# Second product over the adjacency matrix: when ScalarE asks for its halves of the first pieces, and in which order VectorE turns tile buffers

### Which function is being tuned?

```python
# first layer
e = concat([p_u * (diag_u * x_u @ W_u) + x_u, p_i * (diag_i * x_i @ W_i) + x_i])
h = adj @ (adj.T @ e)
x = layernorm(x + layernorm(h) * gamma + beta + x)
# second layer
u_intra = tanh([x, t] @ W1 + b1) @ W2 + b2
XB = x @ B.T
u_comm = adj @ XB - sum(adj, axis=1) * XB
out = layernorm(x + u_intra + u_comm)
```

### What was edited?

ScalarE asks for its half of piece 0 ahead of its rounds, and for those of pieces 1, 2 and of 3 and 4 at the end of its rounds 1, 4 and 8. VectorE turns the first six parts (all three `tt` buffers) inside its rounds 10 and 11. The order of the parts becomes buffer by buffer, (0,0), (0,1), (1,0), (1,1), ..., where it was (0,0), (1,0), (2,0), (0,1), (1,1), (2,1), (3,0), (3,1). `wait_slot` waits for the same counts as before for the first pieces.

```diff
-TURNS = [(h, 0) for h in range(TBUF)] + [(h, 1) for h in range(TBUF)] + [(h, c) for h in range(TBUF, TPG) for c in range(PIECES)]
+TURNS = [(h, c) for h in range(TPG) for c in range(PIECES)]
+EARLY = {NG: (0, 2), NG + 1: (2, PIECES * TBUF)}
 FIRST = 5
+FREE_AT = (0, 2, 5, 9, 9)
...
-                eng.wait_ge(p2_done, 2 * (NG * (NB - 1) + (0, 2, 5, 9, 9)[n]))
+                eng.wait_ge(p2_done, 2 * (NG * (NB - 1) + FREE_AT[n]))
...
             copy_yT(NB)
             copy_y(NB)
+            def load_piece(n):
+                wait_slot(act, n)
+                for q in (2, 3):
+                    load_quarter(act, n, q, raw2_act[n])
+            load_piece(0)
             for i in range(ROUNDS):
...
-            for n in range(FIRST):
-                load_piece(n)
+                for n in range(1, FIRST):
+                    if FREE_AT[n] == i + 1:
+                        load_piece(n)
...
+            def turn_piece(m, h, c):
+                v, n = m * TPG + h, m * PIECES + c
+                if c == 0 and v >= TBUF:
+                    dve.wait_ge(tt_read, 2 * (v - TBUF + 1))
+                if h == 0:
+                    piece_in(n)
+                blocks = raw2[:, slot_of(n), :, h * TJ * BLK:(h + 1) * TJ * BLK].rearrange("p b (j c) -> p j b c", c=BLK)
+                rows = slice(c * PROWS, (c + 1) * PROWS)
+                dve.transpose(tt[:, v % TBUF, :, rows].rearrange("p j (b r) -> p j b r", r=BLK), blocks).then_inc(tt_made, 1)
...
+                if i in EARLY:
+                    if i == NG:
+                        dve.wait_ge(p2_done, 2 * NG * NB)
+                    for h, c in TURNS[slice(*EARLY[i])]:
+                        turn_piece(0, h, c)
...
-            dve.wait_ge(p2_done, 2 * NG * NB)
             for m in range(NG2):
-                for h, c in TURNS:
+                for h, c in TURNS[PIECES * TBUF if m == 0 else 0:]:
+                    turn_piece(m, h, c)
```

More of the change, by code:

```diff
@@ L678, in _, with piece_in @@
             wide = [P, G, D]
+            def piece_in(n):
+                if n < FIRST:
+                    dve.wait_ge(raw2_sp[n], 32)
+                    dve.wait_ge(raw2_act[n], 32)
+                else:
+                    dve.wait_ge(raw2_pool[slot_of(n)], 16 * Q * ((n - FIRST) // SLOTS + 1))
+            def turn_piece(m, h, c):
[7 more added lines that the diff above has]
+                dve.transpose(tt[:, v % TBUF, :, rows].rearrange("p j (b r) -> p j b r", r=BLK), blocks).then_inc(tt_made, 1)
             add_h(NB, 0)
```

### Where does the old version spend its time?

The page is one execution under the profiler, slowest core; times in us unless marked ns, Lnnn a source line. Parts: engine busy times, 40 slices in busy tenths (PEclk is TensorE's granted clock), DMA queues, the critical chain, the costliest instruction groups (busy, mean ns, idle before and its releaser), DMA issues.

```text
span 879.6 us, 16372 instructions
## 1 busy us (share of the span) xinstructions
PE 776.2 (88%) x6402; PEld 542.6 (62%) x6402; DVE 430.6 (49%) x491; ACT 207.0 (24%) x405; POOL 414.4 (47%) x642
## 2 busy tenths in 40 slices
PE   5889999999999999999999999537687887878785
PEld 4666777777777777777777767414465555646553
DVE  1233332333323332433323357355888888878882
ACT  1332222232222232322232325501011111111110
POOL 6765254543455353554445226304445546454532
PEclk9999999999999999999999999659799999979998
DMA  8999999999999999999999533159999999999970
GB/s 238 300 332 305 322 307 304 306 302 290 313 283 305 298 316 295 305 293 308 294 298 305 148 125 115 64 208 259 348 386 376 393 391 394 384 341 383 375 298 6
DMA packets 131542, 255.42 MB, mean 290 GB/s; under 512 B 49484, under 2 KB 49588, under 8 KB 131508
## 3 DMA queue, kind: packets, MB, share of 16 engines
q0 software_dynamic: 63680, 134.12, 47.9%
q1 hardware_dynamic: 66112, 114.22, 39.7%
q10 hardware_dynamic: 1716, 6.61, 2.2%
HBM read 253.21 MB, written 1.31 MB: 289 GB/s over the span
## 4 chain that ended last, share of the span: by engine, by line
PE 82%; DVE 8%; DMA 4%; ACT 2%; ACTq 1%; issue 1%; POOL 1%; SPq 0%; POOLq 0%; DVEq 0%
PE ps L944 20%; PE ps L799 20%; PE ps L828 20%; PE ps L784 13%; DVE tt L741 6%; DMA raw<-in_adj_dram 4%; PE ps L810 2%; PE ps L766 1%; PE ps L924 1%; ACTq L249 1%; PE ps L891 1%; ACT Zm L282 1%; PE ps L755 1%; PE ps L904 1%; ACT hT L362 1%
## 5 line engine op out<-in xcount | busy, mean ns | idle before, releaser
L261 POOL DMA_DIRECT2D rawq<-in_adj_dram x320 | 226.0, 714 | 228.7 <-DVE VT L606 222.3
L944 PE MATMUL ps<-tt,Zm 128*64 128x256 f32 x1600 | 210.0, 412 | 66.0 <-DVE tt L741 66.0
L741 DVE STREAM_TRANSPOSE tt<-raw 128x1280 f32<-128x1280 f32 x160 | 228.9, 1483 | 66.0 <-PE ps L944 49.5
L944 PEld LDWEIGHTS ps<-tt,Zm 128*64 128x64 f32 x1600 | 136.4, 148 | 125.6 <-issue 69.7
L799 PE MATMUL ps<-raw,E 128*64 128x256 f32 x1600 | 192.3, 385 | 0.0
L392 ACT COPY AT<-ps 128x1024 f32<-128x1024 f32 x120 | 115.6, 1015 | 287.2 <-PE ps L828 286.8
L799 PEld LDWEIGHTS ps<-raw,E 128*64 128x64 f32 x1600 | 114.7, 139 | 58.4 <-issue 3.2
L613 DVE TENSOR_TENSOR hT<-hT,ps 128x512 f32<-128x512 f32 x60 | 41.2, 687 | 182.0 <-PE ps L828 182.0
L784 PE MATMUL ps<-ident,raw 128*128 128x128 f32 x960 | 117.9, 276 | 0.0
L784 PEld LDWEIGHTS ps<-ident,raw 128*128 128x128 f32 x960 | 103.7, 141 | 21.2 <-issue 20.8
L828 PE MATMUL ps<-AT,y 128*64 128x256 f32 x960 | 116.8, 385 | 0.0
(11 more groups left out here) (84 smaller groups left out, 387.2 us busy)
## 6 DMA issues: line engine op xcount, KB each, us to landing
raw<-in_adj_dram SPq DMA_DIRECT2D x100, 1024.0 KB, 7.7
raw<-in_adj_dram POOLq DMA_DIRECT2D x140, 640.0 KB, 10.8
rawq<-in_adj_dram POOLq DMA_DIRECT2D x320, 128.0 KB, 5.6
raw<-in_adj_dram SPq DMA_DIRECT2D x10, 640.0 KB
raw<-in_adj_dram ACTq DMA_DIRECT2D x10, 640.0 KB
out_dram<-X SPq DMA_DIRECT2D x20, 64.0 KB, 5.3
X<-in_x_dram SPq DMA_DIRECT2D x1, 512.0 KB, 9.6
X<-in_x_dram SPq DMA_DIRECT2D x1, 384.0 KB, 8.0
```

The source lines that it names most:

```text
L261: eng.dma_start(rawq[q * BLK:(q + 1) * BLK, slot, :, :], src).then_inc(rawq_in[slot], 16)
L741: dve.transpose(tt[:, v % TBUF, :, rows].rearrange("p j (b r) -> p j b r", r=BLK), blocks).then_inc(tt_made, 1)
L944: ins = pe.matmul(acc(m)[half:half + D, :], Zm[:, k, :], tt[:, v % TBUF, i, :], start=(k < 2), stop=(k >= SETS - 2))
```

### How fast was the old version?

| what | value |
|---|---|
| PE busy | 776.2 us (88%) |
| DVE busy | 430.6 us (49%) |
| ACT, POOL busy | 207.0 us (24%), 414.4 us (47%) |
| `tt<-raw` on DVE (L741) | 160 turns, 228.9 us, mean 1483 ns; 66.0 us idle before them |
| `ps<-tt,Zm` on PE (L944) | 1600 instructions, 210.0 us; 66.0 us idle before them, for DVE |
| DMA, highest slice of the page | 394 GB/s |
| first request of GpSimd for a later piece | 592.97 us |
| last `ps<-tt,Zm` of the chain ends | 869.9 us |

### What was predicted before the run?

Landing pieces were to bound the steady blocks, at 13.3 us by DMA. Gains of 11 + 6 + 14 = 31 us, and a few more from shorter low-clock stretches, were taken as 35 us: 854 us predicted, range 838 to 870.

### Did it help?

Faster: a run takes 4.2% less time than it did.

The changed kernel takes 850.3 us (median of 4 runs, 845.46 to 852.98) where the kernel before takes 887.18 us (4 runs, 884.38 to 890.05). The ratio is 0.9578, 95% interval 0.9515 to 0.9641. The profiled execution took 852.98 us, its span is 851.3 us.

The account below looks back on a forecast made before the run.

Parts of the forecast that it names:

- 11 us at the start: Between rounds and second product: early requests and turns end TensorE's 14.43 us wait, less some 3 us delay; net 11 us.
- 6 us at the third block: First to third product: ScalarE's half of piece 4 lands before it is wanted; two blocks took 33.7 us; gain 6 us.
- 14 us in the steady blocks: Steady part of the second product: a block goes from 14.0 to about 13.2 us, 17 blocks save some 14 us.
- 4 us of low-clock stretches: Whole kernel: a few more us from shorter low-clock stretches, taking the sum of 31 to 35; a few such stretches remain.
- ScalarE's four requests at the end of round 8: In the rounds: requests cost about 1.3 us each; the four in round 8 delay the last groups by some 3 us.
- six turns into idle time: Within the rounds: six early turns, about 8.6 us at 1.43 us each, fall into VectorE's idle time, so the wait goes.
- TensorE's wait at the block's end: Each steady block's end: TensorE's 2.92 us wait for two turns goes once parts are turned buffer by buffer.
- the 13.2 us of the forecast: Steady part of the second product: predicted time of a block after the change, about 13.2 us from 14.0.
- its own floor of 13.3: Steady part: pieces become the limit, 5.24 MB a block at 394 GB/s is 13.3 us.
- The rival: Second product: short gaps keep TensorE at 1.2 GHz, blocks over 15 us, end near 905 us; slower by over 1%: 0.02.

### Why was the prediction right, and where its terms were off?

The forecast was 854 us in a range of 838 to 870, faster by over 1% with a chance of 0.94; measured were 850.3 us against 887.18. The main cause of the gain is in two parts. Turning buffer by buffer took away a hand-off wait of 2.5 us that stood at every block's end on top of all else, and left the DMA to set the pace, which hides the blocks that TensorE runs partly at its low clock: that order alone took the kernel from 885.1 to 870.0 us. Having ScalarE's halves of the first pieces asked for within the rounds ended the standstill before the second product and at its third block: with the requests and six early turns but the old order the kernel took 864.35 us. Together 15 and 21 us make 36 of the 37 us measured, with an interval of some 5 us on each part.

That the sum came out so near is partly luck. The forecast added up 11 us at the start, 6 us at the third block, 14 us in the steady blocks and 4 us of low-clock stretches to 35 us; the traces show 11.0, 12.0 and 10.0 us for the first three and 0.8 us behind the 20th block, 33.8 us, and the fourth is no term beside the third. One term was half of what it should be, and what the others had too much made up for it.

1. *Start of the second product, 11 us forecast: 11.0 us in the trace, 12 to 13 us in others.* The stretch from ScalarE's copy of `y` to TensorE's first product went from 75.3 to 64.3 us, and TensorE's idle time of 14.43 us before that product went. The cost was put too high: ScalarE's four requests at the end of round 8 were said to delay the last groups by 3 us. They stand in its queue for 2.93 us, and in the three other kernels with early requests ScalarE's last copy of `Z` comes 59.1 to 59.2 us after the copy of `y`, where it came at 57.6 us before: 1.5 us later. In the traced execution of the whole change it comes at 61.1 us, as TensorE's granted clock fell earlier there (eight instructions of the rounds that start 40.2 us after the copy take 1.97 us at a granted clock of 0.50, and 1.10 us at 1.00 in the traces of the other kernels). In those three kernels the first product starts 62.3, 62.4 and 63.5 us after the copy.

2. *The early turns were given a part in this that they don't have.* The forecast put six turns into idle time and said that so the wait goes. With all turns moved back behind the rounds the kernel took 848.49 us (846.94 to 850.0) against 850.3 (845.46 to 852.98), no longer than with them, and TensorE waited 1.09 us for its first buffer. What held VectorE was the piece that had not been asked for; once it is there, two turns are enough for TensorE to start. The early turns bring the first refill request forward by 1.9 us and the second batch by 0.9 us (83.5 us after the copy of `y` against 84.4), and the kernel's time does not show it.

3. *First product to third block, 6 us forecast: 12 us measured (33.7 to 21.7).* The forecast saw that ScalarE's late half of piece 4 held the third block, and took what it cost as 33.7 us less two blocks of 14.0 us. But while pieces are at hand nothing but VectorE and TensorE sets the pace, and in the new order the first two blocks took 11.2 and 10.6 us. With the new order alone the same stretch took 32.2 us, with the early requests and the old order 29.4, with both 21.7: here the two parts help each other by 6 us.

4. *The steady blocks, 14 us forecast: 10 us measured, and not where the forecast put them.* From the third block to the 20th a block took 14.0 us before and 13.4 after, not 13.2. The forecast said that TensorE's wait at the block's end goes. It does not: TensorE is idle for 42.6 us in these 17 blocks before and for 34.1 us after, now for turns that themselves wait for landing pieces. In the kernel before, the wait of 2.50 us came at every block's end whatever the clock:

```profile
817.53 5.93 PE L944 MATMUL ps<-tt,Zm 128*64 128x256 f32 x40 [2.50 <-DVE tt L741]
...
832.07 4.54 PE L944 MATMUL ps<-tt,Zm 128*64 128x256 f32 x40 [2.51 <-DVE tt L741]
...
845.22 4.54 PE L944 MATMUL ps<-tt,Zm 128*64 128x256 f32 x40 [2.51 <-DVE tt L741]
```

Nine of its 17 blocks, with the first two buffers at the high clock, took 13.15 us, which is no longer than the 13.4 us of after. The other eight took 14.5 to 16.1 us, in all 14.6 us more than 17 blocks of 13.15 us. In the kernel after, every block takes 12.9 to 14.0 us. So the 10 us saved here are the price of the low-clock blocks, and not that of the wait: had the clock stayed high, the new order would have gained nothing in this stretch (an estimate: 17 x 13.15 = 223.6 us by the hand-off and 17 x 13.3 = 226 us by the DMA, against the 228.1 us of after). The limit is as forecast. VectorE's waits there are for DMA, the queues move 398 GB/s where 383 stood, and 5.24 MB of pieces and 0.07 MB of output a block at 398 GB/s are 13.3 us; the 13.2 us of the forecast lay below its own floor of 13.3. With half of the bytes left out of the refill the kernel took 806.63 us and a block 11.1 us, so the DMA is the limit, by 2.3 us a block.

5. *Low-clock stretches.* Some remain, as forecast, but they no longer cost; the forecast had put "a few more" microseconds on their getting shorter. In the kernel before, the first two buffers of a block took 4.54 us at the high clock (2.4 GHz) and 5.9 to 7.5 us where the granted clock had fallen for part of them to the low one (1.2 GHz), and a block then took, for instance, 14.5 us (817.53 to 832.07) instead of 13.15 (832.07 to 845.22). In the kernel after, such a block shows in the timeline too:

```profile
804.32 6.22 PE L957 MATMUL ps<-tt,Zm 128*64 128x256 f32 x40 [2.09 <-DVE tt L703]
...
817.68 2.38 PE L957 MATMUL ps<-tt,Zm 128*64 128x256 f32 x20 [1.03 <-DVE tt L703]
...
830.88 2.38 PE L957 MATMUL ps<-tt,Zm 128*64 128x256 f32 x20 [1.93 <-DVE tt L703]
```

The block with the low clock took 13.36 us (804.32 to 817.68) and the next one, at the high clock, 13.20. Over the 17 blocks the six with a low clock took 13.5 us on average and the eleven others 13.4: TensorE has room under the pace of the DMA, and a slow stretch only shortens its next wait. The rival, that spread gaps would keep the clock low for good and end near 905 us, did not come: the granted clock was 0.91 to 0.97 in the windows from 640 to 820 us, before it was 0.89 to 0.97. The Trainium skill (TensorE: Matmul & The Clock Gate, "Part 1: The HAM clock gate") names the same two levels and states that matmuls at the low one start N / 1.2 GHz apart, an estimate of 0.43 us for a pair of 256 columns; this case's trace agrees, as pairs of weight loads in the first product of the stage start 0.42 to 0.43 us apart (587.04, 587.46, 587.89 in the kernel before).

### What carries over to other kernels?

When two engines hand rotating buffers to each other, let the producer finish the buffer that the consumer takes first before it begins the next; an order that spreads over all buffers makes the consumer wait at every turn of the ring for two units of work. Such a wait is paid in full in every block, and each slow stretch of the consumer comes on top of it; where a stream of data sets the pace instead, a slow stretch of the consumer fits into its slack. So compare the new limit with the quick blocks of the old kernel as well as with their average: here the quick blocks had nothing to gain. Ask for the first data of a stage as soon as its memory is free and from a queue that is not blocked by program order; making the first buffers themselves ahead of time then adds little. When a hand-off wait is removed look for what the faster loop will ask of the DMA: here 13.3 us a block were its floor, and an experiment with half the bytes shows that floor plainly.

### What did the runs show of the hardware that was not expected?

ScalarE's and SyncE's requests together moved no more than one of them alone. In the kernel before, ScalarE's alone (queue q10) moved this in the window 575 to 585 us (packets, MB, share of 16 engines):

```profile
DMA packets 441, 2.11 MB, mean 211 GB/s; under 512 B 28, under 2 KB 28, under 8 KB 441
...
q10 hardware_dynamic: 441, 2.11, 51.0%
```

With SyncE's (q1) in flight as well, in the kernel after, window 525 to 575 us, it was no more:

```profile
DMA packets 2168, 10.48 MB, mean 210 GB/s; under 512 B 128, under 2 KB 128, under 8 KB 2163
...
q1 hardware_dynamic: 1186, 5.70, 27.8%
q10 hardware_dynamic: 977, 4.72, 22.9%
```

The two shares are 50.7% of 16 engines' time, while GpSimd's requests of the same quarters reach 398 GB/s at a share of 1.04. The Trainium skill (DMA: Bandwidth & Descriptors, "Why a DMA increments its semaphore by 16 and not by 1") states that a transfer is split over the largest number of engines up to 16 that divides the slowest dimension of both sides, and that SyncE's and ScalarE's transfers take the lowest-numbered ones. The source of a quarter has 8 as its slowest dimension (`e x c` with `SHARES` = 8); by that rule both queues would use the same 8 of 16 engines. The trace's half share and unchanged 210 GB/s agree. SyncE's queue as such is not held to one half: in the first layer of the kernel after (window 100 to 500 us) it brings 1 MB loads whose slowest dimension is 128, with GpSimd's loads beside them, and takes more:

```profile
q1 hardware_dynamic: 42919, 85.22, 64.5%
```

No run here changed the shape of the second layer's quarters. The half rate cost nothing in the kernel after: the 13.1 MB of the first five pieces were in by about 583 us, and VectorE waited for none of them: its first wait for a piece in the second product ends at 613.94 us and is for a refilled one.
